# A decoder kernel: three float16 products for each float32 one in queries, gate and up, two heads prepared in the opening, the outputs one place on

### What is the reference?

```python
x = _layernorm(x + _L1_xattn_ref(x, ctx_512, ...))   # x: (32, 100, 256), ctx_512: (32, 1444, 64)
x = _layernorm(x + _L1_ffn_ref(x, w_gate, w_up, w_down))

def _L1_xattn_ref(hidden_q, kv_c, Wq, w_kc_q, w_kc_kv, W_qr, W_kr, Wo):   # 16 heads
    q_hk = (hidden_q @ Wq.T).reshape(b, s, H, K)
    q_big = jnp.einsum('bshk,hkq->bshq', q_hk, w_kc_q)
    ...                                              # kv_rope: kv_c turned by position
    q_r = jnp.einsum('bshq,hqr->bhsr', q_big, W_qr)
    k_r = jnp.einsum('bld,hdr->bhlr', kv_rope, W_kr)
    attn = jax.nn.softmax(jnp.einsum('bhsr,bhlr->bhsl', q_r, k_r), axis=-1)
    ctx_c = jnp.einsum('bhsl,bld->bhsd', attn, kv_rope)
    ctx_lat = jnp.einsum('bhsd,hkd->bshk', ctx_c, w_kc_kv)
    return ctx_lat.reshape(b, s, H * K) @ Wo.T

def _L1_ffn_ref(x, w_gate, w_up, w_down):            # 256 -> 1024 -> 256
    gated = jax.nn.silu(x @ w_gate.T) * (x @ w_up.T)
    return gated @ w_down.T
```

### Which lines change?

Score weights, gate and up weights and their inputs are kept as two float16 parts, high and low; the weights are scaled by 64 and the scale is taken out after the product. A float32 product becomes three float16 ones (high x high, high x low, low x high). ScalarE writes the high parts and VectorE the low ones: for each head in `prepare_head`, for `turn` and `flip` (the inputs), and for the FFN weights in eight pieces during the first slot (`split`). The heads 14 and 15 are prepared in the opening, between its maxima, with fewer fillers there. A slot's output product comes after its neighbouring value products, and the first half of the last one a pair later.

```diff
+WSCALE = 64.0
...
-        score_w = sb("score_w", [P, DC, HX, LAT])
+
+        score_w = sb("score_w", [P, 2, DC, HX, LAT], F16)
...
-        qparts = per_slot("qparts", [T, H1, 4, HD1], F16)
-        kparts = per_slot("kparts", [T, H1, 4, HD1], F16)
+        parts_room = sb("parts", [P, 2 * SLOTS, FF], F16)
+        qparts, kparts = [[parts_room[0:T, n * SLOTS + j, 0:4 * H1 * HD1].rearrange("t (h s d) -> t h s d", h=H1, s=4)
+                           for j in range(SLOTS)] for n in range(2)]
+        w_f1s = [[parts_room[:, (2 * n + low) * DC:(2 * n + low + 1) * DC, :] for low in range(2)] for n in range(2)]
...
-        x, y, xTx = xf, attn, xT
+        x, y = xf, attn
+        xTx = [b[:].bitcast(F16) for b in xT]
...
-        xTf = sb("xTf", [P, DC, T])
+        xTf = sb("xTf", [P, DC, 2 * T], F16)
...
-        PREPARE = {prep_points[n * len(prep_points) // (3 * HX)]: n for n in range(3 * HX)}
-        assert len(PREPARE) == 3 * HX
+
+        PREP_EARLY = 3 * (HX - 2)
+        PREPARE = {prep_points[n * len(prep_points) // PREP_EARLY]: n for n in range(PREP_EARLY)}
+        assert len(PREPARE) == PREP_EARLY
...
-        FILL_TURN, FILL_QUERY, FILL_MAX, FILL_ROW, FILL_CHUNK = 4, 4, 2, 4, 4
+        FILL_TURN, FILL_QUERY, FILL_MAX, FILL_ROW, FILL_CHUNK = 4, 2, 1, 4, 4
...
-            late = [("out_begin", j, 0)] if g == NPAIR - 2 else []
+            late = [("out_begin", j, 0)] if g == NPAIR - 1 else []
+            if g in SPLIT_AT:
+                late.append(("split", SPLIT_AT.index(g), 0))
...
             else:
                 items = [("row", U + 1, 0)] if U + 1 < NU else []
+                items += pairs
                 items += [("out", j - 1, 0)] if u == 0 and j > 0 else []
-                items += pairs + chunks[:1] + [("context", U, 0)] + chunks[1:] + everything + late
+                items += chunks[:1] + [("context", U, 0)] + chunks[1:] + everything + late
...
+        SPLITS = 2 * DC * 2
+        SPLIT_AT = [u * PAIRS + p for u in range(UNITS) for p in (PAIRS - 2, PAIRS - 1)]
+
+        def split_piece(n):
+            which, c, half = n // (2 * DC), n // 2 % DC, n % 2
+            lo, hi = half * FF // 2, (half + 1) * FF // 2
+            return [w_f1s[which][low][:, c, lo:hi] for low in range(2)] + [(w_f1g, w_f1u)[which][:, c, lo:hi]]
...
             ends = [("front_end", j, 0) for j in range(SLOTS)]
-            return ends[:1] + [("turn", 0, 0)] + late + [("query", 0, 0)] + ends[1:] \
-                + maxima_of(0, 0, MAXIMA) + [("row", 0, 0), ("query", 1, 0)] \
-                + [("chunk", 0, 0), ("chunk", 1, 0)]
+            prep = [("prep", n, 0) for n in range(PREP_EARLY, 3 * HX)]
+            items = ends[:1] + [("turn", 0, 0)] + late + prep[:1] + [("query", 0, 0)] + ends[1:] + prep[1:2]
+            for k in range(MAXIMA):
+                items += maxima_of(0, k, k + 1) + prep[2 + k:3 + k]
+            return items + [("row", 0, 0), ("query", 1, 0)] + [("chunk", 0, 0), ("chunk", 1, 0)]
...
-        BY_ACT = ("row", "turn", "flip")
+        BY_ACT = ("row",)
...
-                free = [b for b in WORK if b != held and (at > switch or b not in LATE_BANKS)]
+                free = [b for b in WORK if b != held and (at > switch or b not in LATE_BANKS) and (at > prepared or b != HEAD_BANK)]
...
-                        pe.wait_ge(sem("head_stored"), h)
+                        pe.wait_ge(sem("head_high"), h)
...
                 elif third == 1:
+                    if h >= 1:
+                        pe.wait_ge(sem("head_stored"), h)
...
+            def split_product(out, w, src):
+
+                terms = [(c, low_w, low_x) for c in range(DC) for low_w, low_x in ((0, 0), (0, 1), (1, 0))]
+                for n, (c, low_w, low_x) in enumerate(terms):
+                    last = mm(out, w[low_w][c], src[:, c, low_x * T:(low_x + 1) * T], n == 0, n == len(terms) - 1)
                 return last
...
+                    if what == "prep":
+                        prepare_head(i)
                     if what == "row" and i == 0:
+                        pe.wait_ge(sem("head_stored"), HX)
...
-                            for c in range(DC):
-                                last = mm(out[:, pair * T:(pair + 1) * T],
-                                          score_w[:, c, h:h + 2, :].rearrange("p h l -> p (h l)"),
-                                          xTx[j][:, c, :], c == 0, c == DC - 1)
+                            last = split_product(out[:, pair * T:(pair + 1) * T],
+                                                 [[score_w[:, low, c, h:h + 2, :].rearrange("p h l -> p (h l)")
+                                                   for c in range(DC)] for low in range(2)], xTx[j])
...
                         released(pe, ("flip", i, 0))
+                        pe.wait_ge(sem("w_split"), SPLITS)
+                        for n in range(HPB):
+                            m = k * HPB + n
+                            last = split_product(out[:, n * T:(n + 1) * T],
+                                                 [[w[:, c, m * P:(m + 1) * P] for c in range(DC)] for w in w_f1s[what == "up"]],
+                                                 xTf)
+                        last.then_inc(sem("work_ready"), 1)
+                    elif what == "down":
                         pe.wait_ge(sem("late_weights"), 16 * len(late_loads))
-                        feature_major(out, w_f1g if what == "gate" else w_f1u, xTf, range(k * HPB, (k + 1) * HPB))\
-                            .then_inc(sem("work_ready"), 1)
-                    elif what == "down":
...
-            pe.wait_ge(sem("head_stored"), HX)
+            pe.wait_ge(sem("head_stored"), HX - 2)
...
-                    run(score_w[:, :, h, :], psum[:, 3, D:D + DC * LAT].rearrange("p (c d) -> p c d", c=DC))\
-                        .then_inc(sem("head_stored"), 1)
+                    run(score_w[:, 0, :, h, :], psum[:, 3, D:D + DC * LAT].rearrange("p (c d) -> p c d", c=DC), scale=WSCALE)\
+                        .then_inc(sem("head_high"), 1)
...
+                    elif what == "split":
+                        high, low, w = split_piece(i)
+                        need(act, "kT1_sb", SLOTS - 1)
+                        act.wait_ge(sem("late_weights"), 16 * len(late_loads))
+                        run(high, w, scale=WSCALE).then_inc(sem("w_high"), 1)
...
                         act.wait_ge(sem("xT4"), 1)
-                        run(xTx[0][:], two(front_bank[0])).then_inc(sem("xT4_sb"), 1)
+                        run(xTx[0][:, :, 0:T], two(front_bank[0])).then_inc(sem("x_high"), 1)
...
                         if what == "turn":
-                            run(xTx[i][:], two(w)).then_inc(sem("act_read"), 1)
+                            run(xTx[i][:, :, 0:T], two(w)).then_inc(sem("x_high"), 1)
...
-                            run(q_hl[i % 2][0:LAT, 0:HU], even)
-                            run(q_odd[i % 2][LAT:P, :], odd)
-                            run(q_hl[i % 2][0:LAT, HU:UQ], odd).then_inc(sem("q_high"), 1)
+                            run(q_hl[i % 2][0:LAT, 0:HU], even, scale=1.0 / WSCALE)
+                            run(q_odd[i % 2][LAT:P, :], odd, scale=1.0 / WSCALE)
+                            run(q_hl[i % 2][0:LAT, HU:UQ], odd, scale=1.0 / WSCALE).then_inc(sem("q_high"), 1)
                         elif what == "flip":
-                            run(xTf[:], two(w)).then_inc(sem("act_read"), 1)
+                            run(xTf[:, :, 0:T], two(w)).then_inc(sem("f_high"), 1)
                         else:
-                            run(fhid[:, k, :], w[:, 0:HPB * T], ACT.Tanh, scale=0.5).then_inc(sem("tanh"), 1)
+                            run(fhid[:, k, :], w[:, 0:HPB * T], ACT.Tanh, scale=0.5 / WSCALE).then_inc(sem("tanh"), 1)
...
+            def prepare_head(n):
+
+                h, third = divmod(n, 3)
+                if third == 2:
+                    dve.wait_ge(sem("head_high"), h + 1)
+                    V.scalar_tensor_tensor(out=score_w[:, 1, :, h, :], scalar=WSCALE, in1=score_w[:, 0, :, h, :],
+                                           in0=psum[:, 3, D:D + DC * LAT].rearrange("p (c d) -> p c d", c=DC),
+                                           op0=ALU.mult, op1=ALU.subtract).then_inc(sem("head_stored"), 1)
...
+            def lower(parts, w):
+
+                return V.tensor_tensor(parts[:, :, T:2 * T], w[:, 0:DC * T].rearrange("p (c t) -> p c t", c=DC),
+                                       parts[:, :, 0:T], ALU.subtract)
...
-                        V.scalar_tensor_tensor(out=fhid[:, k, :], in0=w[:, 0:HPB * T], scalar=0.5, in1=fhid[:, k, :],
+                        V.scalar_tensor_tensor(out=fhid[:, k, :], in0=w[:, 0:HPB * T], scalar=0.5 / WSCALE ** 2, in1=fhid[:, k, :],
...
+                    elif item == ("turn", 0, 0):
+                        need(dve, "x_high", i)
+                        lower(xTx[i], front_bank[0]).then_inc(sem("xT4_sb"), 1)
+                    elif what == "turn":
+
```

(34 more changed lines are left out.)

### What did one profiled run look like?

The page is one execution under the profiler, slowest core; times in us unless marked ns, Lnnn a source line. Parts: engine busy times, 40 slices in busy tenths (PEclk is TensorE's granted clock), DMA queues, the critical chain, the costliest instruction groups (busy, mean ns, idle before and its releaser), DMA issues.

```text
span 532.5 us, 10193 instructions; the slowest of 8 cores (529.3 to 532.5 us)
## 1 busy us (share of the span) xinstructions
PE 492.4 (92%) x3902; PEld 360.1 (68%) x3902; DVE 331.7 (62%) x623; ACT 228.2 (43%) x630; POOL 269.7 (51%) x268
## 2 busy tenths in 40 slices
PE   3999899898999999889999999999999999999895
PEld 2966568686777677755666668766668756665694
DVE  1386857468456667876667766587755687573232
ACT  1623443124545556414565533455444355455111
POOL 9055501125293320014889975359853398678201
PEclk9999999999999999999999999999999999999899
DMA  7960000002212222800000000000000000000000
GB/s 200 287 164 1 2 1 1 0 2 70 70 37 70 70 71 71 269 5 1 0 7 11 1 1 1 6 18 2 2 0 1 11 14 1 1 1 1 2 1 17
DMA packets 13755, 19.85 MB, mean 37 GB/s; under 512 B 2523, under 2 KB 9976, under 8 KB 13578
## 3 DMA queue, kind: packets, MB, share of 16 engines
q1 hardware_dynamic: 13706, 19.18, 12.7%
HBM read 18.20 MB, written 0.41 MB: 35 GB/s over the span
## 4 chain that ended last, share of the span: by engine, by line
PE 75%; DVE 11%; ACT 8%; issue 3%; DMA 1%; POOL 1%; SPq 0%; ACTq 0%; POOLq 0%; DVEq 0%
PE psum L612 71%; PE psum L701 2%; ACT prob_ring L984 2%; ACT probsT L984 2%; DMA a_bo<-in_L_attn_bo 1%; DVE pmax L1409 1%; DVE xf_tok L1203 1%; PE psum L650 1%; PE psum L815 1%; DVE stat L1195 1%; ACT hid L984 1%; DVE kblock L1364 1%; DVE drec L1419 1%; ACT q_hl L984 0%; PE psum L791 0%
## 5 line engine op out<-in xcount | busy, mean ns | idle before, releaser
L984 ACT ACTIVATE prob_ring<-psum 120x400 f32<-120x400 f32 (+2 forms) x224 | 101.2, 467 | 149.5 <-PE psum L612 147.1
L1558 POOL TENSOR_TENSOR scores<-scores,prob_ring 120x800 f32<-120x800 f32 x63 | 119.3, 1894 | 25.4 <-ACT prob_ring L984 19.9
L1409 DVE TENSOR_REDUCE pmax<-psum 100x2 f32<-100x960 f32 (+1 forms) x96 | 107.7, 1156 | 33.5 <-PE psum L612 33.4
L612 PE MATMUL psum<-prob_ring,ctx_tok 120*64 120x200 f32 (+1 forms) x768 | 75.6, 339 | 0.0
L612 PE MATMUL psum<-q_hl,hid 128*120 128x400 f16 (+1 forms) x192 | 67.8, 353 | 3.8 <-ACT prob_ring L984 1.3
L612 PEld LDWEIGHTS psum<-prob_ring,ctx_tok 120*64 120x64 f32 (+1 forms) x768 | 50.9, 136 | 21.8 <-issue 9.7
L612 PE MATMUL psum<-hid,q_hl 128*100 128x480 f16 (+1 forms) x192 | 54.9, 367 | 3.7 <-DVE q_hl L1401 2.3
L612 PEld LDWEIGHTS psum<-q_hl,hid 128*120 128x120 f16 (+1 forms) x192 | 25.2, 132 | 37.7 <-ACT prob_ring L984 19.1
L612 PE MATMUL psum<-q_hm,kblock 65*121 65x400 f16 (+1 forms) x144 | 48.0, 334 | 0.0
L1558 POOL TENSOR_TENSOR scores<-prob_ring 121x800 f32<-121x800 f32 x16 | 30.1, 1883 | 32.8 <-ACT prob_ring L984 32.5
L1481 POOL TENSOR_TENSOR kblock<-expq,rows_sb 128x400 f16<-128x400 f16 x32 | 26.5, 852 | 35.8 <-PE psum L612 26.2
(11 more groups left out here) (188 smaller groups left out, 900.1 us busy)
## 6 DMA issues: line engine op xcount, KB each, us to landing
prob_ring<-in_head_w SPq DMA_DIRECT2D x16, 288.0 KB, 2.8
f_W<-in_L_ffn_W SPq DMA_DIRECT2D x2, 1024.0 KB, 11.6
prob_ring<-in_head_w SPq DMA_DIRECT2D x16, 96.0 KB, 2.8
ctx_tok<-in_ctx SPq DMA_DIRECT2D x4, 360.0 KB
a_weights<-in_a_weights SPq DMA_DIRECT2D x1, 1024.0 KB
prob_ring<-in_head_w SPq DMA_DIRECT2D x16, 64.0 KB, 3.0
f_W<-in_L_ffn_w_gate SPq DMA_DIRECT2D x1, 1024.0 KB, 6.9
a_weights<-in_L_ffn_w_up SPq DMA_DIRECT2D x1, 1024.0 KB, 9.2
```

Of the source, the lines that this page charges most:

```text
L612: return nc.tensor.matmul(out, lhsT, rhs, start=start, stop=stop)
L984: return nc.scalar.activation(out, in_, func, **kw)
L1409: V.tensor_reduce(pmax[:, 2 * heads:2 * heads + 2, piece:piece + 1], w[0:T, :, 0:chunk_at((piece + 1) * CPIECE) - chunk_at(piece * CPIECE) ...
L1558: G.tensor_tensor(psums[0:K, :, :], old[0:K, :, :], prob[g % 4][0:K, :, :], ALU.add)\
```

### What were the times without the change?

| | |
|---|---|
| time, median of 3 runs | 534.37 us |
| the profiled execution's own time | 534.32 us |
| its span, slowest core | 532.5 us (cores: 529.3 to 532.5) |
| TensorE busy (products) | 492.4 us, 92% of the span |
| TensorE busy (weight loads) | 360.1 us, 68% |
| VectorE busy | 331.7 us, 62% |
| ScalarE busy | 228.2 us, 43% |
| GpSimd busy | 269.7 us, 51% |
| chain that ended last | TensorE 75%, VectorE 11%, ScalarE 8% |
| granted TensorE clock, mean | 0.996 to 0.998 of full speed |

### Did it help?

Run time went down by 0.59%.

The changed kernel takes 532.13 us (median of 11 runs, 529.36 to 533.13), beside 534.6 us for the kernel before on the same chips (11 runs). The ratio is 0.9941, with a 95% interval from 0.9922 to 0.9960: faster by 0.4 to 0.8%, where 517 us, 3.3% less, was predicted.

What follows compares the result with a forecast made beforehand. TensorE was taken to bound the slots' loop. From 534.4 us, products took off 17.8 and outputs 2, splits and low halves added 2, front effects cancelled: 516.6, say 517 us, range 510 to 525.

Steps and rivals of the forecast that it cites:

- products and outputs: Slots' loop: shorter query, gate and up products save 17.8 us; moving the output products saves about 2 us.
- the sum: Whole kernel: 534.4 - 17.8 - 2 + 2 = 516.6, say 517 us.
- TensorE limits the loop, so a shorter product shows in the time: Slots' loop, 340 to 420 us: TensorE busy 78.00 of 80 us, so its savings should leave the time nearly in full.
- A block of gate or up products takes 1.08 us: FFN gate or up block: 24 float16 instructions at 0.045 us, 1.08 us in place of 1.76.
- A query's products take 0.54 us: Query products: 12 float16 instructions at 0.045 us, 0.54 us in place of 0.97.
- All 16 gate and up blocks save 0.68 us each: Gate and up products: 16 blocks at 0.68 us each save 10.9 us.
- The output product's wait of 1.6 us goes: Last slot's output product: TensorE's 1.61 us wait for the normalised context should go; about 2 us with the other slots.
- The eight pieces may hold up the exponentials: 2 us: First slot: splitting eight FFN weight pieces on ScalarE and VectorE, with low halves on VectorE, adds 2 us.
- The two heads moved out of the front and VectorE's wait for ScalarE at the other fourteen cancel: Front: TensorE freed by moving two heads out and VectorE's in-order waits for ScalarE were let cancel.
- The rival named in the prediction: Front: VectorE, held at fourteen heads for ScalarE's high half, delays attention rounds 1.4 us each, 20 in all; 537 us; slower 0.05.

### Why was the prediction wrong?

The main cause of the small gain is the splitting of the gate and up weights in the first slot, eight pieces of which ScalarE writes the high half and VectorE the low half. The prediction added 2 us for them, with nothing worked out behind the figure; they cost about 10: without them the kernel took 520.2 us where the change took 532.1, and on core 4 (mean granted clock 0.993 and 0.995) the span fell from 527.3 to 517.6 us. That is the step that failed. A second one is a term put at nothing: the two heads that were moved into the opening made it 4.4 us longer. And products and outputs gave 16.1 of the 19.8 us forecast. On core 4 the kernel gained 2.0 us where the sum had 17.8; the three make up the 15.8 between (7.7 for the pieces beyond their 2 us, 4.4 and 3.7).

Point by point:

- *TensorE limits the loop, so a shorter product shows in the time.* Right once TensorE is not kept waiting. With the splits left out, the way on core 4 from the first unit's row maxima to the end fell from 290.8 us (529.3 - 238.5) to 274.7 us (517.6 - 242.9): 16.1 of the 19.8 us forecast for products and outputs. The next two points are 3.2 of the 3.7 us that are missing.
- *A block of gate or up products takes 1.08 us.* Right: two blocks took 2.16 us, 45 ns an instruction. *A query's products take 0.54 us.* Slightly off: 0.63 us, so 16 x 0.09 = 1.4 us less gain than the sum had.
- *All 16 gate and up blocks save 0.68 us each.* Not quite in the tail, where the last slots' FFN stands alone: there TensorE, done earlier, waited 1.20 us for the last slot's normalised row and 0.57 us for VectorE's gated product (PE timeline of the changed kernel, core 4; neither wait is in the kernel before):

```profile
509.44 0.36 PE L675 MATMUL psum<-ident_sb,attn 100*128 100x100 f32 x2 [1.20 <-ACT attn L1025]
...
519.90 1.97 PE L635 MATMUL psum<-f_W,fhid 128*100 128x256 f32 x8 [0.57 <-DVE fhid L1451]
```

- *The output product's wait of 1.6 us goes.* Right by the trace: it starts without a wait. This was not tried by itself.
- *The eight pieces may hold up the exponentials: 2 us.* Too small, and only a part of the way. The work is small (0.63 us on ScalarE and 0.68 us on VectorE for a piece), but each engine takes its list in order. ScalarE's halves did hold up the exponentials, and before them the row of maxima that the next unit's scores need, as below (changed kernel, core 4): TensorE waited 1.3 us for the exponentials and 1.8 for that row. With ScalarE's halves alone the kernel took 525.5 us, 520.2 without any; by the stretch from the first maxima to the end of the fourth unit, which the slowest core's clock does not touch, they cost 3.3 us (70.7 and 67.3 on core 4).

```profile
291.42 0.62 ACT L1025 ACTIVATE parts<-a_weights 128x512 f16<-128x512 f32 x1
292.06 0.50 ACT L1025 ACTIVATE q_hm<-psum 1x400 f16<-1x400 f32 x1
...
292.90 0.35 PE L635 MATMUL psum<-q_hl,hid 128*121 128x400 f16 x1 [0.67 <-ACT q_hm L1025]
```

  The larger part is VectorE's, which the prediction did not name: 6.6 us of the same stretch (77.3 us with both halves). Its low halves stood in front of the maxima that free the banks TensorE needs, and TensorE waited 4.7 us for them. With these halves put one pair of chunks later, all work kept, the kernel took 526.9 us: the wait for the maxima fell to 0.3 us and 5.2 us came back. So their place in the order is what cost. What held VectorE in that place was of two kinds, a wait of 1.35 to 1.77 us for ScalarE's half and low halves that took up to 1.88 us beside GpSimd in place of 0.68; over the four units TensorE's wait grows with the second and not with the first (0.32 us behind a wait of 1.77 us and a low half of 0.69; 1.51 us behind 1.35 and 1.87). How the cost divides was not tried by itself. The rest of the 6.6 us goes with the clock: behind the longest of these waits the granted clock of core 4 fell to 0.91 between 280 and 300 us, about 1.8 us (an estimate, 20 x 0.09). Between 260 and 330 us all eight cores stood at 0.93 to 0.98 in the changed kernel, and at 1.00 before, without the splits, without VectorE's halves, and with these put later.

- *The two heads moved out of the front and VectorE's wait for ScalarE at the other fourteen cancel.* Right in the front, whose last output came at 228.0 us (227.9 before): without VectorE's low halves it came at 225.2, with all heads in the front at 232.1. What the prediction put at nothing is what the two heads cost where they went: the opening grew from 10.6 to 15.0 us, and the first maxima came at 243.0 us, before at 238.5. The rival named in the prediction, VectorE held in the front for ScalarE's high half, 20 us in all, was real and small: VectorE waited 10.2 us for it between 126 and 226 us, of which about 3 us reached the front's end. Waits of VectorE there, changed kernel, then the kernel before:

```profile
DVE score_w L1409 <- ACT score_w L1025: 10.2, 8, 2.4
DVE rowmax L1269 <- PE psum L635: 9.6, 9, 4.0
...
DVE rowmax L1221 <- PE psum L612: 14.1, 10, 6.3
```

  VectorE's listed waits there are 28 us with the change and 31 before: most of the new wait replaces others. Nor would leaving the heads have helped: with all of them in the front again the kernel took 534.0 us (532.1), and core 4 ended at 527.0 us (527.3). In the opening the steps of two heads form a chain through TensorE, ScalarE and VectorE, the maxima may not use the heads' bank, and one product of the maxima waits 1.18 us for the last head's low half. The clock fell there too, but is the smaller part: on cores 6 and 7, granted 1.00 between 228 and 242 us, the opening still took 13.8 us, 3.2 of the 4.4 more. That these 3.2 us are the chain's is read from the traces and was not tried by itself.

### What carries over to other kernels?

Before work is given to an engine that has room by its busy share, read what stands behind it in that engine's order: a piece of 0.7 us that waits 1.4 us for another engine's half, or runs 1.9 us beside a third engine, delays everything after it, and here the banks that the bound engine needs. When two engines make the two halves of something, put the second half so late in its engine's list that the first is surely done and nothing behind it is awaited; that alone was worth 5 us of 532. Work that is moved out of one stage has to be priced in the stage that takes it: two heads cost the opening 4.4 us, about what the front gained. And a preparation that is done once still has to be paid where it stands: here eight small pieces took back more than half of what 192 faster products gave (10 of 16 us).

### What did the runs show of the hardware?

VectorE's low half of a piece reads two operands from SBUF; it took 0.68 us, but 1.88 us where GpSimd's rotation of the keys, which had started at 275.53 us and lasted 1.81, was still running: 277.34 (its end) + 0.55 = 277.89, the end of VectorE's. The low halves of 1.05 and 1.87 us in the same trace also ended 0.55 us after GpSimd's instruction that had started before them, and those that started first took 0.68, while GpSimd's took 1.55 (273.98 us, GpSimd's at 274.01) in place of the 1.04 that it takes without the splits. The Trainium skill, "SBUF — State Buffer", section "SBUF: two separate sides", says that VectorE with two SBUF inputs and a GpSimd instruction that reads SBUF lock the pair of ports that they share for a whole instruction, whichever starts first, and that the other one blocks; the trace agrees, with these numbers. What it costs depends on what is awaited behind it: 1.51 and 2.23 us of TensorE's time behind the low halves of 1.87 and 1.88 us, but 0.3 us in all with the low halves one pair later, two of them still at 1.58 and 1.71 us.

The granted TensorE clock, 1.00 before in the opening, fell in the changed kernel between 228 and 236 us to 0.90 on core 4 and 0.71 on core 3, after TensorE had waited 2.36 us for the normalised row at 225 us (1.42 before) and then ran short groups with gaps. Core 6 had the same wait and stayed at 1.00. A part of these windows ran at the lower of the two levels (1.2 in place of 2.4 GHz): on core 4 the same four instructions of a head's first step took 0.90 us at 228.8 us and 0.52 us at 235.5. Windows of the changed kernel, core 3, then of the kernel before, core 4:

```profile
228.00:236.00 8.00, 6.38 (x39) 4.40 (x38) 3.92 (x10) 1.77 (x7) 1.29 (x3) 0.71 0.91 282
```

```profile
228.00:236.00 8.00, 6.37 (x43) 3.95 (x43) 6.98 (x13) 0.99 (x3) 1.48 (x4) 1.00 0.00 0
```

This differs from core to core and from run to run, and the slowest core counts: of the 11 runs of the changed kernel the four with every core at 0.989 or more took 529.4 to 529.9 us, the seven with a core at 0.981 to 0.984 took 532.1 to 533.1. So some 3 us of the time go with it. Not all of it is lost in the opening: in the profiled execution core 5 ended 2.8 us behind core 4 (530.1 and 527.3 us) with 0.97 (core 4: 0.94) between 228 and 242 us, but 0.93 (core 4: 0.98) between 260 and 330 us, where TensorE waits for the weight splits. More fillers in the opening did not keep core 4's clock up (0.86 there) nor shorten the time (531.7 us); what would hold the clock up in the opening was not found.
